# Paged keys and values gathered into DRAM by indexed DMAs, keys transposed in memory, and casts moved between engines

## The chip, the core and the metric

The kernel runs on one core of one Trainium2 chip. The metric is device time in microseconds of one execution; where several runs are given, their median counts. The engines named below are TensorE (PE; its weight loads appear as PEld), VectorE (DVE), ScalarE (ACT), GpSimd (POOL) and SyncE (SP), whose queue issues the DMAs.

## What is computed

Two transformer layers over x of 8 batch rows x 128 tokens x 512 features. The first applies a LoRA weight picked per batch row and a causal attention of 32 heads of 16. The second, which the change touches, attends over pages of a cache and then runs a feed-forward layer with LoRA factors. Cut to the second attention:

```python
q = rope(rmsnorm(x @ Wq, q_norm_w), pos)       # 32 heads of 128
k = rope(rmsnorm(x @ Wk, k_norm_w), pos)       # 8 heads of 128
v = x @ Wv
kc = k_cache[block_table]                      # 16 pages of 32 keys for each batch row: 512 keys
vc = v_cache[block_table]
k_all, v_all = concat([kc, k]), concat([vc, v])        # 640 keys
scores = where(valid, q @ k_all.T * SCALE, -1e30)      # 4 query heads share a key head
x = x + ffn(softmax(scores) @ v_all @ Wo)
```

The page numbers (`block_table`) are inputs, so the rows to be read are known only when the kernel runs.

## The kernel before

Most matrix products are built from split operands: each operand is split into a high part (a cast to the format that TensorE multiplies) and a low part (the rest), and a product is three matmuls, high x high, high x low and low x high.

The first layer is a loop of 75 ticks (`TICKS`), 8 for each batch row. Each engine has its own program and runs the same ticks; semaphores order them. For each batch row SP stores the transposed q and k into DRAM and loads them again in another layout (`store_kT`, `load_kT`, `store_qT`, `load_qT`, L299 to L328), a round trip on which the scores wait. SP also stores four tables and, from tick 50 on, loads the first weights of the second layer.

The second layer runs over 64 groups, 8 key heads (g) x 8 batch rows (b). The order of the work in a group is written out by hand in each engine's program. In group i TensorE does: scores of 4 query heads with a product of the previous group between them; the projections of group i+1 (`proj`); the transposes of the 4 x 128 cached keys of group i+1 (`cached_kT`, L1404, into a PSUM bank); the transposes of the probabilities in 5 chunks of 128 keys (`p2T`, L1451), each followed some steps later by its product with the values (`pv`, L1464 to L1466); the output projection of group i-1 (`wo2`); and the transposes of the next q (`q2T`) and new k (`new_kT`).

Around it: ACT squares the next q and k, takes the exponentials and makes the high parts PT_h, KT_h, QT_h; DVE takes maxima out of PSUM, multiplies by the rope tables (L814 to L820) and makes low parts (PT_l L867, KT_l L830, QT_l L834). DVE also makes V_h (`v_high`, L844) and the high part of the next head's weights (`split_weight`, L783): one 128x768 or 128x512 piece in each of the groups 1 to 56. POOL normalizes the 4 x 640 probabilities (`norm2`, L612), runs a Newton iteration for the inverse root of the norms (`newton`, 3 rounds, L578 to L588, with L597 behind the last), the rope addition (L603) between its first and its second round, the low part of the weights (L572) and of the values (`split_v`, L607). The key scaling on DVE (L825) waits for the last Newton round.

SP loads the cache two groups ahead (`load_cache`, L330): the page numbers go into registers, and 16 DMAs bring one page each, 32 keys of keys and values side by side. Then it loads the next weight piece as soon as POOL is done with the one before. Each of these queues is in order: an instruction that waits holds what stands behind it.

Of the kernel before, what the change touches and what calls it, by code (L numbers as in the profile page):

```python
# [14 lines left out]
P = 128  # L15
B = 8
# [23 lines left out]

N_LORA, RANK = 16, 32
# [9 lines left out]
def build_program(nc, I, out):  # L51

    ctx = ExitStack()
    with ctx:
# [5 lines left out]

        x1_dram = nc.dram_tensor("x1_dram", [B, P, D], F32, kind="Internal").ap()
# [15 lines left out]
        page_ids = sb("page_ids", [1, B * PAGES_ROW], I32)  # L77
# [3 lines left out]
        kv = [sb(f"kv{k}", [P, CACHED // P, 2 * HD2]) for k in range(2)]  # L81
# [75 lines left out]
        sq_junk = s2("sq_junk", [P, R2 + 1, HD2])  # L157
# [9 lines left out]
        PT_l = [s2(f"PT_l{k}", [P, R2 * P], R32) for k in range(3)]  # L167
        OT_h, OT_l = s2("OT_h", [P, R2 * P], R32), s2("OT_l", [P, R2 * P], R32)
# [67 lines left out]

        def sync_program(e):
            lora_regs = [e.alloc_register(f"lora_id{k}") for k in range(B)]
            page_regs = [e.alloc_register(f"page{k}") for k in range(PAGES_ROW)]
# [33 lines left out]
            def load_gate():  # L273
                e.wait_ge(ev("dv_gate0"), 1)
# [30 lines left out]
            def load_kT(b):  # L305
                e.wait_ge(ev("st_kT"), 32 * (b + 1))
                e.wait_ge(ev("dv_zero"), 4)
# [22 lines left out]
            def load_cache(i):  # L330
                g, b = divmod(i, B)
                if i == 0:
                    e.wait_ge(ev("ld_pages"), 16)
# [65 lines left out]
            load_ids()  # L399
            load_x_t(0)  # L400
# [15 lines left out]
            e.dma_start(page_ids[:, :], I["page_ids"]).then_inc(ev("ld_pages"), 16)  # L416
# [8 lines left out]
            for n in range(TICKS):  # L425
# [54 lines left out]
        def pool_program(e):  # L480
# [7 lines left out]
            def constants():  # L488
                e.memset(ident[:, :], 0.0).then_inc(ev("po_setup"), 1)
# [139 lines left out]
            for n in range(TICKS):  # L629
# [16 lines left out]
                if 0 <= k < 2 * C:  # L646
                    split_weight(0, k // 2, k % 2)
# [1046 lines left out]
```

## Time and profile before

| | |
|---|---|
| time, median of 3 runs (lowest to highest) | 1466.09 us (1464.32 to 1469.26) |
| the profiled execution: its time / its span | 1464.43 / 1462.6 us |
| granted TensorE clock, mean | 0.972 |
| PE busy | 1362.3 us (93%) |
| DVE busy | 1000.9 us (68%) |
| POOL busy | 902.0 us (62%) |
| ACT busy | 799.4 us (55%) |
| DMA moved | 116.00 MB, 79 GB/s |

Busy time is what an engine's instructions take, without waits. An engine that is busy most of the time need not set the end: what sets it is the chain of work that ended last, and a stage's own rows tell what that chain waits for there.

### The profile page before, as it was taken

To read this page: it belongs to the slowest core of one execution; us is meant where nothing else is said; L and a number is where in the kernel's file an instruction comes from. 1 tells how busy PE (TensorE), PEld (TensorE's weight loads), DVE (VectorE), ACT (ScalarE), POOL (GpSimd) and SP (SyncE) were. 2 spreads that over 40 slices of the span, in tenths; PEclk is the share of its full clock that TensorE was granted. 3 is DMA by queue.
4 is the path that set the end of the run, shared out by engine and by line. 5 is a ranking of instruction groups with operands and counts; after the bars stand their busy time and mean duration, and the time that the engine had idled before them with its cause. 6 is when DMAs were issued, how large, how long until landed. Compare 5 with 4: busy or idle time off the path is not lost.

```text
span 1462.6 us, 29667 instructions
## 1 busy us (share of the span) xinstructions
PE 1362.3 (93%) x8080; PEld 1159.9 (79%) x8080; DVE 1000.9 (68%) x2845; ACT 799.4 (55%) x2453; POOL 902.0 (62%) x1364
## 2 busy tenths in 40 slices
PE   4667876699999999999999999999999999999999
PEld 3446664588888888888888888888888888888877
DVE  4345745477777777777777777777777777778842
ACT  2447765455555555555555555555555555555531
POOL 3466413367767666777677666766776677667720
PEclk9879997899999999999999999999999999999999
DMA  6644545122222222221222222222222222232113
GB/s 201 181 110 139 145 114 139 53 76 76 68 62 67 69 62 61 66 81 44 77 59 71 63 65 67 66 60 63 66 62 66 65 76 61 61 71 60 36 41 101
DMA packets 103015, 116.00 MB, mean 79 GB/s; under 512 B 26683, under 2 KB 73148, under 8 KB 101828
## 3 DMA queue, kind: packets, MB, share of 16 engines
q1 hardware_dynamic: 102852, 114.11, 28.7%
q8 instruction: 67, 1.10, 0.3%
q14 instruction: 96, 0.79, 0.2%
HBM read 101.44 MB, written 12.58 MB: 78 GB/s over the span
## 4 chain that ended last, share of the span: by engine, by line
PE 74%; POOL 8%; DMA 5%; DVE 4%; issue 4%; SPq 2%; ACT 2%; POOLq 0%; DVEq 0%; ACTq 0%
PE bank L1464 5%; PE pair L1439 5%; PE pair L1440 5%; PE pair L1441 5%; PE bank L1451 5%; PE bank L1466 4%; PE bank L1465 4%; PE bank L1388 4%; PE bank L1389 4%; PE bank L1387 4%; PE pair L1251 3%; PE pair L1253 3%; PE pair L1252 3%; PE bank L1253 2%; PE pair L1451 2%
## 5 line engine op out<-in xcount | busy, mean ns | idle before, releaser
L612 POOL TENSOR_TENSOR prob<-prob,inv 128x640 f32<-128x640 f32 x256 | 315.4, 1254 | 67.6 <-DVE inv L862 60.2
L1131 ACT ACTIVATE prob<-prob,nm 128x640 f32<-128x640 f32 x256 | 212.8, 831 | 174.2 <-DVE nm L853 174.2
L853 DVE CUSTOM_DVE_ANT_0 prob<-pair,key_mask,q_nscale 128x640 f32<-128x640 f32 x256 | 225.4, 883 | 37.7 <-PE pair L1441 34.8
L1138 ACT ACTIVATE PT_h<-bank 128x512 fp32r<-128x512 f32 x214 | 125.4, 597 | 123.7 <-PE bank L1451 123.7
L1439 PE MATMUL pair<-KT_h,QT_h 128*128 128x320 f32 x512 | 159.6, 312 | 1.4 <-DVE xT_l L776 1.4
L1440 PE MATMUL pair<-KT_l,QT_h 128*128 128x320 f32 x512 | 159.1, 311 | 0.0
L1441 PE MATMUL pair<-KT_h,QT_l 128*128 128x320 f32 x512 | 158.9, 310 | 0.0
L867 DVE TENSOR_TENSOR PT_l<-bank,PT_h 128x512 fp32r<-128x512 f32 x214 | 143.3, 684 | 2.3 <-ACT PT_h L1138 1.8
L787 DVE TENSOR_TENSOR VN_l<-bank,VN_h 128x128 fp32r<-128x128 f32 x64 | 18.7, 292 | 173.6 <-ACT VN_h L1110 173.6
L1464 PE MATMUL bank<-PT_h,V_h 128*128 128x512 f32 x256 | 124.2, 485 | 4.3 <-DVE PT_l L867 2.8
L1451 PE MATMUL bank<-ident,prob 128*128 128x128 f32 x856 | 124.7, 272 | 0.0
L603 POOL TENSOR_TENSOR qk<-qk,qk_sin 128x640 f32<-128x640 f32 x64 | 100.2, 1565 | 38.9 <-DVE qk_sin L820 38.9
L1070 ACT ACTIVATE p<-p,nm 128x128 f32<-128x128 f32 x256 | 99.2, 394 | 44.6 <-DVE nm L744 44.5
L578 POOL TENSOR_TENSOR nr_t<-rstd 128x5 f32<-128x5 f32 x192 | 41.3, 215 | 122.8 <-DVE nr_x L801 117.8
L607 POOL TENSOR_TENSOR V_l<-kv,V_h 128x512 fp32r<-128x512 f32 x64 | 83.0, 1296 | 53.3 <-DVE V_h L844 53.3
L1451 PEld LDWEIGHTS bank<-ident,prob 128*128 128x128 f32 x856 | 102.0, 141 | 11.8
L1251 PE MATMUL pair<-wog_h,OT_h 128*128 128x512 f32 x256 | 107.0, 418 | 1.8 <-DVE OT_l L872 1.8
L1439 PEld LDWEIGHTS pair<-KT_h,QT_h 128*128 128x128 f32 x512 | 96.9, 189 | 7.9 <-DVE xT_l L776 1.8
L1104 ACT ACTIVATE sq_junk<-bank 128x128 f32<-128x128 f32 x256 | 67.2, 277 | 63.4 <-PE bank L1389 63.4
L1253 PE MATMUL pair<-wog_h,OT_l 128*128 128x512 f32 x256 | 101.7, 397 | 0.0
L1252 PE MATMUL pair<-wog_l,OT_h 128*128 128x512 f32 x256 | 101.6, 397 | 0.0
L1440 PEld LDWEIGHTS pair<-KT_l,QT_h 128*128 128x128 f32 x512 | 97.0, 189 | 5.6
(211 smaller groups left out, 3955.8 us busy)
## 6 DMA issues: line engine op xcount, KB each, us to landing
kv<-in_kv_cache SPq DMA_DIRECT2D x1024, 32.0 KB, 1.7
tabs<-tabs_dram SPq DMA_DIRECT2D x64, 256.0 KB, 3.5
wst<-in_w_qkv SPq DMA_DIRECT2D x32, 384.0 KB, 3.5
wost<-in_w_o SPq DMA_DIRECT2D x32, 256.0 KB, 3.1
lw_raw<-in_lora_w SPq DMA_DIRECT2D x7, 1024.0 KB, 5.5
qst<-qk_dram SPq DMA_DIRECT2D x48, 128.0 KB, 3.5
xr<-in_x_t SPq DMA_DIRECT2D x8, 256.0 KB, 3.4
qk_dram<-qkT_h SPq DMA_DIRECT2D x8, 256.0 KB, 2.1
```

The source lines that it names most:

```text
L612: e.tensor_tensor(prob[:, h, :], prob[:, h, :], inv2[:, h:h + 1].broadcast_to([P, KEYS]), ALU.mult)\
L853: e.tensor_tensor_reduce(out=prob[:, h, :].rearrange("p (a k) -> p a k", a=2), in0=pair[h % 2][:, :, 0:KEYS // 2], in1=key_mask[:, b, :].r ...
L867: e.tensor_tensor(PT_l[n % 3][:, :], (b6, b7, b2)[n % 3], f32(PT_h[n % 3][:, :]), ALU.subtract)\
L1131: e.activation(prob[:, h, :], prob[:, h, :], ACT.Exp, bias=nm2[:, h:h + 1], scale=-1.0, accum_out=sum2[:, h:h + 1]).then_inc(ev("ac_exp2"), 1)
L1251: e.matmul(o, ah, bh, start=(n == 0), stop=False)
L1252: e.matmul(o, ah, bl, start=False, stop=False)
L1253: last = e.matmul(o, al, bh, start=False, stop=(n == len(pairs) - 1))
L1439: e.matmul(o, QT_h[:, hc], KT_h[:, ks2], start=True, stop=False)
L1440: e.matmul(o, QT_h[:, hc], KT_l[:, ks2], start=False, stop=False)
L1441: last = e.matmul(o, QT_l[:, hc], KT_h[:, ks2], start=False, stop=True)
L1451: last = e.transpose(t[:, P * h:P * (h + 1)], prob[:, h, P * c:P * (c + 1)], ident[:, :])
L1464: e.matmul(b5, vh, PT_h[k][:, :], start=(c == 0), stop=False)
```

## The change

Each layout of the cache is prepared on the host as 4 KB rows, a quarter of a page for one head and one kind (keys with the features ahead of the tokens, so already transposed; values as they are). Inside the kernel, one indirect DMA on POOL (`gather_rows`) collects 128 such rows, one for each page of all 8 batch rows, into SBUF, and SP stores them to `rows_dram` (`store_rows`). 64 of these pieces, 8 for each head, are needed. The first 12 are gathered in the first layer, every third tick from tick 12, staged in the idle `kv` buffers; the other 52 one in each of the groups 0 to 51, staged in `rows_in`. A group's cache load is then two DMAs out of `rows_dram`, one for keys in runs of 128 bytes, one for values.

The transposes of cached keys leave TensorE. KT_h comes from SBUF and not from PSUM, at an earlier place in ACT's order; KT_l moves from DVE to POOL, behind `norm2`. V_h and the high parts of the weights move from DVE to ACT. Some semaphores are merged under one name, the page numbers are loaded at the start, and the squares write into `qk_sin` and not into a buffer of their own. The core of the diff:

```diff
+PIECES = 2 * C
+PIECE = HD2 * PAGE // C
+PIECES1 = 12
...
-        page_ids = sb("page_ids", [1, B * PAGES_ROW], I32)
+        page_ids = sb("page_ids", [B * PAGES_ROW, 1], I32)
...
-        kv = [sb(f"kv{k}", [P, CACHED // P, 2 * HD2]) for k in range(2)]
+        kv = [sb(f"kv{k}", [P, 2, CACHED]) for k in range(2)]
+        kT_in = [t[:, 0, :] for t in kv]
+        v_in = [t[:, 1, :].rearrange("p (c d) -> p c d", c=CACHED // P) for t in kv]
...
-        sq_junk = s2("sq_junk", [P, R2 + 1, HD2])
+        sq_junk = qk_sin[:, :, :, :].rearrange("p h a d -> p h (a d)")
...
+        GATHER_FROM, GATHER_EVERY = 12, 3
+
+        def staged(m):
+            return flat(kv[m % 2][:, :, :]) if m < PIECES1 else rows_in[:, :]
...
             def load_cache(i):
...
-                e.load(page_regs, page_ids[0:1, PAGES_ROW * b:PAGES_ROW * (b + 1)])
-                since(e, "pe_tk", i - 1)
+                rows = slice(PAGES_ROW * b, PAGES_ROW * (b + 1))
+                if b == 0:
+                    gathered = max(PIECES * (g + 1), PIECES1)
+                    e.wait_ge(ev("st_rows0"), 16 * (gathered // 2))
+                    e.wait_ge(ev("st_rows1"), 16 * (gathered // 2))
+                since(e, "ac_kt", i - 1)
+                since(e, "po_kt", i - 1)
+                e.dma_start(kT_in[i % 2].rearrange("p (k t) -> p k t", t=PAGE),
+                            rows_dram[g, 0, rows, :].rearrange("k (d t) -> d k t", t=PAGE)).then_inc(ev(f"ld_kT{i % 2}"), 16)
                 since(e, "po_vl", i - 1)
-                for k in range(PAGES_ROW):
-                    page = e.snap(page_regs[k], min_val=0, max_val=PAGES - 1)
-                    j, c = k % (P // PAGE), k // (P // PAGE)
-                    e.dma_start(kv[i % 2][PAGE * j:PAGE * (j + 1), c, :],
-                                I["kv_cache"][g, bass.ds(page, 1), :, :].rearrange("a p n -> (a p) n"))\
-                        .then_inc(ev(f"ld_kv{i % 2}"), 16)
+                e.dma_start(v_in[i % 2], rows_dram[g, 1, rows, :].rearrange("k (t d) -> (k t) d", d=HD2)
+                            .rearrange("(c p) d -> p c d", p=P)).then_inc(ev(f"ld_kv{i % 2}"), 16)
+
+            def store_rows(m):
+                g, kind, c = m // PIECES, m % PIECES // C, m % C
+                e.wait_ge(ev(f"ld_rows{m % 2}"), 16 * (m // 2 + 1))
+                e.dma_start(rows_dram[g, kind, :, PIECE * c:PIECE * (c + 1)], staged(m))\
+                    .then_inc(ev(f"st_rows{m % 2}"), 16)
...
             load_ids()
+            e.dma_start(page_ids[:, :], I["page_ids"]).then_inc(ev("ld_pages"), 16)
             load_x_t(0)
...
+                m = (n - GATHER_FROM) // GATHER_EVERY - 1
+                if (n - GATHER_FROM) % GATHER_EVERY == 0 and 0 <= m < PIECES1:
+                    store_rows(m)
                 k = n - (8 * (B - 2) + 2)
...
             for i in range(GROUPS):
                 if i + 2 < GROUPS:
                     load_cache(i + 2)
+                m = i + PIECES1
+                if m < PIECES * KV2:
+                    store_rows(m)
...
         def pool_program(e):
...
+            def gather_rows(m):
+                if m == 0:
+                    e.wait_ge(ev("ld_pages"), 16)
+                    e.wait_ge(ev("pe_leff"), 4)
+                since(e, f"st_rows{m % 2}", 16 * (m // 2))
+                if m >= PIECES1:
+                    e.wait_ge(ev(f"st_rows{(m - 1) % 2}"), 16 * ((m - 1) // 2 + 1))
+                e.indirect_dma_start(staged(m), None, I["kv_pages"][:, :],
+                                     bass.IndirectOffsetOnAxis(ap=page_ids[:, :], axis=0),
+                                     element_offset=m * PAGES * PIECE).then_inc(ev(f"ld_rows{m % 2}"), 16)
...
+            def cached_kT_low(i):
+                e.wait_ge(ev("ac_kt"), i + 1)
+                since(e, "pe_s2", 4 * i)
+                e.tensor_tensor(KT_l[:, 0:CACHED], kT_in[i % 2], f32(KT_h[:, 0:CACHED]), ALU.subtract)\
+                    .then_inc(ev("po_kt"), 1)
...
+                m = (n - GATHER_FROM) // GATHER_EVERY
+                if (n - GATHER_FROM) % GATHER_EVERY == 0 and 0 <= m < PIECES1:
+                    gather_rows(m)
...
             phase1_done(e)
+            cached_kT_low(0)
             split_v(0)
             for i in range(GROUPS):
                 for h in range(R2):
                     norm2(i, h)
                 if i + 1 < GROUPS:
+                    cached_kT_low(i + 1)
                     newton(i + 1, (0,))
...
+                if i + PIECES1 < PIECES * KV2:
+                    gather_rows(i + PIECES1)
                 if i + 1 < GROUPS:
                     split_v(i + 1)
...
         def vector_program(e):
...
-                if nxt:
-                    cached_kT_low(i + 1)
-                for piece in split_in[i]:
-                    split_weight(*piece)
...
-                if nxt:
-                    v_high(i + 1)
...
         def scalar_program(e):
...
             def squares(i):
                 since(e, "dv_nr_x", i)
+                since(e, "po_rope", i)
...
             def cached_kT_high(i):
-                e.wait_ge(ev("pe_tk"), i + 1)
+                e.wait_ge(ev(f"ld_kT{i % 2}"), 16 * (i // 2 + 1))
                 since(e, "pe_s2", 4 * i)
-                e.activation(KT_h[:, 0:CACHED], b0, ACT.Copy).then_inc(ev("ac_kt"), 1)
+                e.activation(KT_h[:, 0:CACHED], kT_in[i % 2], ACT.Copy).then_inc(ev("ac_kt"), 1)
...
                 exp2(i, 3)
                 if nxt:
+                    cached_kT_high(i + 1)
                     squares(i + 1)
...
                 pT2_high(i, 1)
-                if nxt:
-                    cached_kT_high(i + 1)
+                for piece in split_in[i]:
+                    split_weight(*piece)
                 pT2_high(i, 2)
...
                 if nxt:
                     new_kT_high(i + 1)
+                    v_high(i + 1)
...
         def tensor_program(e):
...
                     for part in range(3):
                         proj(i + 1, part)
-                    cached_kT(i + 1)
```

## Rows read from the trace of the kernel before

**Rows 1.** Who waited for whom, whole span: total us, times, longest.
```profile
PEld bank L1464 <- DVE PT_l L867: 21.9, 64, 0.5
```
**Rows 2.** Chain of waits around 1000 to 1026 us: start, us, what.
```profile
1000.07 0.44 PE pair L1404 x4
...
1020.65 1.57 POOL qk L603
...
1022.45 0.40 POOL nr_t L581
```
**Rows 3.** Timeline of POOL, groups 0, 17 and 62: start, us, instruction.
```profile
304.17 1.56 POOL L603 TENSOR_TENSOR qk<-qk,qk_sin 128x640 f32<-128x640 f32 x1 [0.60 <-DVE qk_sin L820]
...
307.98 0.32 POOL L597 TENSOR_SCALAR q_nscale<-rstd 128x4 f32<-128x4 f32 x1
...
321.48 1.56 POOL L603 TENSOR_TENSOR qk<-qk,qk_sin 128x640 f32<-128x640 f32 x1 [0.60 <-DVE qk_sin L820]
...
601.41 1.56 POOL L603 TENSOR_TENSOR qk<-qk,qk_sin 128x640 f32<-128x640 f32 x1 [0.60 <-DVE qk_sin L820]
...
605.42 0.32 POOL L597 TENSOR_SCALAR q_nscale<-rstd 128x4 f32<-128x4 f32 x1
...
618.91 1.56 POOL L603 TENSOR_TENSOR qk<-qk,qk_sin 128x640 f32<-128x640 f32 x1 [0.60 <-DVE qk_sin L820]
...
1388.91 1.57 POOL L603 TENSOR_TENSOR qk<-qk,qk_sin 128x640 f32<-128x640 f32 x1 [0.59 <-DVE qk_sin L820]
...
1392.74 0.30 POOL L597 TENSOR_SCALAR q_nscale<-rstd 128x4 f32<-128x4 f32 x1
```
**Rows 4.** Groups of instructions by line and shape: count | busy us, mean ns | idle before.
```profile
L607 POOL TENSOR_TENSOR V_l<-kv,V_h 128x512 fp32r<-128x512 f32 x64 | 83.0, 1296 | 53.3 <-DVE V_h L844 53.3
...
L830 DVE TENSOR_TENSOR KT_l<-pair,KT_h 128x512 fp32r<-128x512 f32 x64 | 43.6, 682 | 0.0
...
L1404 PE MATMUL pair<-ident,kv 128*128 128x128 f32 x256 | 38.4, 272 | 1.3 <-DMA kv<-in_kv_cache 1.3
...
L783 DVE CAST wg_h<-wst 128x768 fp32r<-128x768 f32 x32 | 18.7, 584 | 4.0 <-DMA wst<-in_w_qkv 4.0
```
**Rows 5.** Chain of waits up to 300 us, shares by line.
```profile
by line: DMA qk_dram<-qkT_l 10.7%; issue 10.1%; POOL key_mask L537 5.4%; DMA qk_dram<-qkT_h 4.2%; SPq L313 4.1%; DMA wst<-in_w_qkv 3.9%; SPq L327 3.7%; DMA qst<-qk_dram 3.4%; POOL lw_l L514 3.1%; PE bank L1258 2.2%; PE pair L1364 1.9%; POOL
```
**Rows 6.** Timeline of ACT, one group of the second layer.
```profile
600.08 0.61 ACT L1115 ACTIVATE KT_h<-pair 128x512 fp32r<-128x512 f32 x1
602.78 0.60 ACT L1138 ACTIVATE PT_h<-bank 128x512 fp32r<-128x512 f32 x1 [2.09 <-PE bank L1451]
```
**Rows 7.** Timeline of POOL, end of one group and start of the next.
```profile
605.82 1.84 POOL L572 TENSOR_TENSOR wg_l<-wst,wg_h 128x768 fp32r<-128x768 f32 x1
608.06 1.30 POOL L607 TENSOR_TENSOR V_l<-kv,V_h 128x512 fp32r<-128x512 f32 x1 [0.40 <-DVE V_h L844]
610.32 5.06 POOL L612 TENSOR_TENSOR prob<-prob,inv 128x640 f32<-128x640 f32 x4 [0.96 <-DVE inv L862]
```
**Rows 8.** Timeline of SP, one group of the second layer.
```profile
607.68 0.36 SPq L358 DMA_DIRECT2D wst<-in_w_qkv  x1
...
609.78 8.07 SPq L349 DMA_DIRECT2D kv<-in_kv_cache  x16
```
**Rows 9.** Timeline of SP, first layer, one batch row.
```profile
169.93 0.42 SPq L303 DMA_DIRECT2D qk_dram<-qkT_l  x1
173.12 2.66 SPq L313 DMA_DIRECT2D kbd<-qk_dram  x6
```
**Rows 10.** DMA view: queue total (share of 16 engines), issues with median us to landing.
```profile
q1 hardware_dynamic: 102852, 114.11, 28.7%
...
wst<-in_w_qkv SPq DMA_DIRECT2D x32, 384.0 KB, 3.5
...
tabs_dram<-acc SPq DMA_DIRECT2D x4, 512.0 KB, 4.4
...
kv<-in_lora_b SPq DMA_DIRECT2D x2, 512.0 KB, 5.5
```

More of the change, by code:

```diff
@@ L235, in build_program @@
         FFN_AT = GROUPS - 6
+        GATHER_FROM, GATHER_EVERY = 12, 3
+        def staged(m):
+            return flat(kv[m % 2][:, :, :]) if m < PIECES1 else rows_in[:, :]
+        ZEROED = {"gate": 1, "vp": 4, "kbd, qst": 8}
+        CONSTANT = {"ident 0": 1, "ident": 2, "causal 0": 3, "causal": 4, "iota": 6}
         def sync_program(e):
             lora_regs = [e.alloc_register(f"lora_id{k}") for k in range(B)]
-            page_regs = [e.alloc_register(f"page{k}") for k in range(PAGES_ROW)]
             def load_ids():
@@ L273, in load_gate @@
             def load_gate():
-                e.wait_ge(ev("dv_gate0"), 1)
+                e.wait_ge(ev("dv_zero"), ZEROED["gate"])
                 for j in range(GJ):
@@ L603, in rope @@
                 e.tensor_tensor(qk[:, :, :, :], qk[:, :, :, :], qk_sin[:, :, :, :], ALU.add).then_inc(ev("po_rope"), 1)
+            def gather_rows(m):
[8 more added lines that the diff above has]
+                                     element_offset=m * PAGES * PIECE).then_inc(ev(f"ld_rows{m % 2}"), 16)
             def split_v(i):
-                e.wait_ge(ev("dv_vh"), i + 1)
-                e.tensor_tensor(V_l[:, :, :], kv[i % 2][:, :, HD2:], f32(V_h[:, :, :]), ALU.subtract)\
+                e.wait_ge(ev("ac_vh"), i + 1)
+                e.tensor_tensor(V_l[:, :, :], v_in[i % 2], f32(V_h[:, :, :]), ALU.subtract)\
                     .then_inc(ev("po_vl"), 1)
+            def cached_kT_low(i):
[3 more added lines that the diff above has]
+                    .then_inc(ev("po_kt"), 1)
             def norm2(i, h):
@@ L777, in x1T_low @@
                                 ALU.subtract).then_inc(ev("dv_x1T"), 1)
-            def split_weight(g, c, kind):
-                raw, hi, lo = weight_buffers(g, kind)
-                e.wait_ge(ev(f"ld_wg{kind}"), 16 * (C * g + c + 1))
-                since(e, ("pe_kv", "pe_wo2")[kind], B * (g - 1))
-                e.tensor_copy(hi[:, c, :], raw[:, :]).then_inc(ev(f"dv_wg{kind}"), 1)
             def new_v_low(i):
@@ L839, in new_kT_low @@
                     .then_inc(ev("dv_ktn"), 1)
-            def v_high(i):
-                e.wait_ge(ev(f"ld_kv{i % 2}"), 16 * PAGES_ROW * (i // 2 + 1))
-                since(e, "pe_pv", KC * i - 1)
-                e.tensor_copy(V_h[:, :, :], kv[i % 2][:, :, HD2:]).then_inc(ev("dv_vh"), 1)
             def max2(i, h):
@@ L1125, in new_kT_high, with v_high, split_weight @@
                 e.activation(KT_h[:, CACHED:], b4[:, 0:P], ACT.Copy).then_inc(ev("ac_ktn"), 1)
+            def v_high(i):
+                e.wait_ge(ev(f"ld_kv{i % 2}"), 16 * (i // 2 + 1))
+                since(e, "pe_pv", KC * i - 1)
+                e.activation(V_h[:, :, :], v_in[i % 2], ACT.Copy).then_inc(ev("ac_vh"), 1)
+            def split_weight(g, c, kind):
+                raw, hi, lo = weight_buffers(g, kind)
+                e.wait_ge(ev(f"ld_wg{kind}"), 16 * (C * g + c + 1))
+                since(e, ("pe_kv", "pe_wo2")[kind], B * (g - 1))
+                e.activation(hi[:, c, :], raw[:, :], ACT.Copy).then_inc(ev(f"ac_wg{kind}"), 1)
             def exp2(i, h):
@@ L1204, in scalar_program @@
                     sines()
+                k = n - (8 * (B - 2) + 2) - 2
+                if 0 <= k < 2 * C:
+                    split_weight(0, k // 2, k % 2)
                 if n == STEPS + 4:
@@ L1212, in scalar_program @@
             phase1_done(e)
+            v_high(0)
             for i in range(GROUPS):
@@ L1396, in proj @@
                               for c in range(C)]).then_inc(ev("pe_kv"), 1)
-            def cached_kT(i):
-                if i == 0:
-                    e.wait_ge(ev("ac_q1"), B)
-                e.wait_ge(ev(f"ld_kv{i % 2}"), 16 * PAGES_ROW * (i // 2 + 1))
-                since(e, "dv_s2", 4 * i)
-                for c in range(CACHED // P):
-                    last = e.transpose(b0[:, P * c:P * (c + 1)], kv[i % 2][:, c, 0:HD2], ident[:, :])
-                last.then_inc(ev("pe_tk"), 1)
             def q2T(i):
@@ L1660 @@
     w_o2 = a["L0_cond2_Wo"].reshape(D, KV2, R2, HD2).transpose(1, 3, 2, 0)
-    kv_cache = np.concatenate([a["L0_cond2_k_cache"], a["L0_cond2_v_cache"]], axis=-1)
+    kv_pages = np.stack([a["L0_cond2_k_cache"].transpose(2, 0, 3, 1).reshape(KV2, PAGES, HD2 * PAGE),
+                         a["L0_cond2_v_cache"].transpose(2, 0, 1, 3).reshape(KV2, PAGES, PAGE * HD2)])
     arrays = {
```

55 lines of the change are left out of this document (23 added, 32 removed).

## Prediction

> **What bounds the kernel now.** The span has a first layer (to about 291 us) and 64 groups of the second layer, some 17.4 us each. I read the engine totals first, then the waits, then the chain of waits, then the timelines. TensorE is busy nearly all the time, so the first thought is that whatever is taken from TensorE comes off the end. Two views speak against that. In the waits, TensorE's weight load for L1464 waits 64 times, once per group, for DVE's PT_l [rows 1]. The chain of waits shows what that is [rows 2]: from the end of the projections over POOL's rope pass (L603), two Newton rounds on POOL, the key scaling on DVE (L825) and PT_l to the L1464 of chunk 3. The four cached-key transposes (L1404, 0.44 us per group) lie beside that chain: after the projections and before that L1464 TensorE has work of its own, and gets there early.
>
> How tight this chain holds the group is seen on POOL [rows 3]. Group 0 casts no weights on DVE: from the end of rope to L597 it takes 307.98 - 305.73 = 2.25 us, and the next rope starts 17.31 us after this one. With the 768-column cast on DVE the same stretch takes 605.42 - 602.97 = 2.45 us, and the group 17.50. Chain and group grow by the same 0.2. One Newton instruction that takes 0.20 us elsewhere takes 0.40 there [rows 2], while DVE runs a cast of 0.58 [rows 4]. So the group is that chain, not TensorE's work, and the casts stretch it.
>
> The first layer is bounded by something else: of the chain up to 300 us the largest shares are the stores of q and k to DRAM and SP's issues around them [rows 5], a round trip per batch row in which each transfer waits for the last.
>
> **The change part by part, second layer.** (a) TensorE loses 4 transposes per group, 0.44 x 64 = 28 us of its work [rows 2, 4]. They stand beside the chain, so I price them at 0. What covers them is the Newton chain. Without that cover they would give 28 us.
> (b) DVE loses the low part of the keys (0.68), the cast of values and the weight cast (0.58) [rows 4]. Its waiting was not the bound, except that POOL no longer stands still beside the weight casts. Over 2.25 us each, the 63 stretches from rope to L597 (first and last in [rows 3]) have 10.8 us too much in all. Four groups near the end keep a cast on DVE, for the FFN kernel, and about 1.0 of it. Gain: 9.8 us.
> (c) ACT takes these casts. A 128x512 copy there takes 0.61 [rows 6], 768 columns at most 0.61 x 1.5 = 0.92. The weight cast stands where the K copy left a gap: ACT would next work at 602.78, the K copy ends at 600.69 [rows 6]. The values are cast where ACT waits for DVE. Price 0. If that cover is gone, 0.9 us per group.
> (d) POOL takes the low part of the keys: 128x512 from SBUF, 1.30 as for V_l [rows 4]. It stands behind the four passes over prob, which begin at 610.32 and last 5.06 [rows 7]. Behind it comes one Newton round, half of 2.25 us, and then the rope of 618.91 [rows 3], so that round has to start by 617.8. 610.32 + 5.06 + 1.30 = 616.7 is earlier. Price 0; each us later than that would go into the chain.
> (e) POOL issues an indirect DMA in 52 groups, between the weight pass and V_l, and the passes over prob that TensorE's transposes wait for are queued behind it. Nothing in this trace is such an instruction. From below, a plain issue on SP, 0.36 [rows 8]; from above, 16 page DMAs of 32 rows in 8.07 us [rows 8], so 128 rows in 2.0 us. I take 1.3, nearer the middle, as neither row builds addresses from a list on POOL. Room: 610.32 - 607.66 - 1.30 = 1.36 us [rows 7], less 0.1 for gaps, is 1.25 in groups with the long weight pass and 1.8 in the others. Some 0.5 more is covered by the time that TensorE no longer spends on (a). So 0 up to 1.75 us. Above that half of the excess goes into the group, since a late prob also delays the next one: at 2.0, 0.12 us in half of the groups, 3 us.
> (f) SP loses 14 of 16 issues per group (8.07 us), none of them late. It gains a wait: the store of gathered rows waits for POOL's gather, and behind it on SP stand the next weight load and the next cache load. The weights were issued at 607.68 [rows 8], at once when POOL was through. Now they come after gather, store and 0.4 us of issue. See the first rival. The key load becomes one DMA in runs of 128 bytes, 2048 of them; at the mean of this trace, 28.7% x 16 x 1462.6 us over 102,852 packets = 65 ns [rows 10], that is 8.4 us on 16 engines, at the start of a group, for keys that are first read in the next: price 0 as well.
> (g) At the seam the low part for group 0 (1.3) comes to stand before the first scores, and group 1's keys no longer wait for 16 page DMAs, for which L1404 idled 1.3 [rows 4]. Price 0.
> (h) The list of pages is loaded at SP's start, where SP waits for the LoRA ids (at most 0.4 us), the squares write into qk_sin and so wait for a rope that is a group old, and merged semaphores order the same work: 0.
>
> **First layer.** 12 gathers and 12 stores of 512 KB are added while the round trips run. Gather 2 stands on POOL right before oT_low, which TensorE waits for: 1.3 (0.36 to 2.0). Two stores are issued inside a round trip: 2 x 0.43 = 0.9. A store queued ahead of a critical one delays it: the k store issued at 169.93 was through only at 173.12, when the next step could go, with a load of a LoRA weight ahead of it [rows 9]. A 512 KB store lands in 4.4 us [rows 10], so the delay is between 0 (drained in time) and 4.4. I take 1.5 at three places (one in each of the batch rows 3, 4 and 5), as most of the stores go out while SP waits for DVE anyway: 4.5. Four gathers fall into a round trip on the same DMA engines, 0 to 2.2 us each (half of the 4.4), taken 0.5: 2.0. The first weight casts sit in a chain from load to split and are 0.2 longer on ACT, four times: 0.8. Sum 9.5 us, bounds 1 and 26.
> By the Trainium skill, page "DMA: Bandwidth & Descriptors", section "Issuing engines are not separate DMA queues", transfers issued by POOL run on the same 16 engines as SP's and interleave, so the gathers give no free second path; no row here shows a transfer from POOL, and by the page's 436 GB/s each would hold all of them for 1.2 us, 4.8 us in place of the 2.0 (an estimate).
>
> **Sum.** -9.8 + 9.5 = -0.3 on the profiled execution of 1464.4 us (span 1462.6 and 1.8 around it). That execution lies 1.7 below the median of the runs shown, so on the median 1466.1 - 0.3, rounded 1466.
>
> **Rivals.** 1. Weights late (slower). If gather and store take long, ACT waits for the weights and holds PT_h and QT_h, which are in the chain. Gather issued at 607.7, landing L later; then store and weight issue 0.4 each, some 2 us of store drained and 3.5 for the weights [rows 10]: there at about 614 + L. ACT can begin its 0.9 as late as 620.3 - 0.9 = 619.4 (602.78 and a group of 17.5, [rows 6]). So it decides from L = 5.5 us. Loads and stores of 512 KB land 4.4 to 5.5 after the issue [rows 10], 1 us more for POOL's own issue: 5.4 to 6.5, on both sides of the point. At 6.2, 0.7 us in 24 long-weight groups, 17 us: 1483. For it: the rows. Against it: the 5.5 was a load in the crowded first layer. By the Trainium skill, same page, "Anatomy of one DMA - SWDGE (gpsimd) path", such a transfer takes 2.0 us and bytes / 436 GB/s, here 3.2 us (an estimate), which would leave the weights in time.
> 2. POOL becomes the bound: an issue of 3 us costs (3 - 1.75) / 2 = 0.6 or 0.35 per group, 26 us in 52 groups: 1492.
> 3. TensorE's time counts after all, because the chain gives way: 28 us less, with 9.5 paid: 1447. For it, engine totals; against it, TensorE's own work, 17.5 less the 0.34 that it waits at L1464 [rows 1], is 17.2 us, and even group 0 does not come down to it [rows 3].
> 4. The first layer hides what is added: 1457.
> 5. It hides nothing, 25 us: 1482, as each 512 KB store delays a round trip.
> That the change does not do what it says could show only as transposes still on TensorE; the code has none.
>
> **How the numbers follow.** Forecast 0.48 (own range 1458 to 1474), rival 1 0.12, rival 2 0.08, rival 3 0.12, rival 4 0.10, rival 5 0.10. A measurement here tells about 0.3%, 4.4 us, from no change. Of the forecast's 0.48, 0.30 lies within that, 0.09 on each side. Faster: 0.12 + 0.10 + 0.09 = 0.31. Same 0.30. Slower: 0.30 + 0.09 = 0.39. The range 1450 to 1490 leaves out rival 3, part of rival 2 and tails, about 0.2.
>
> **What would show it.** Right: rope to L597 at 2.25 us in all groups and groups at 17.3; the wait at L1464 grown to about 0.6 us per group with DVE's PT_l as its releaser; the second layer starting about 10 us later. Wrong: groups under 17.2 (rival 3), POOL without idle time and prob waited for by TensorE (rival 2), ACT waiting for wst (rival 1), SP waiting for gathered rows in front of the q and k stores (rival 5).

## The result, and the profile after

The changed kernel takes 1480.24 us (median of 4 runs, 1478.05 to 1482.99) where the kernel before takes 1467.46: ratio 1.009, 95% interval 1.0063 to 1.0118. It is slower by 0.9%; the forecast was no change, 1466, with a range of 1450 to 1490.

The page of the profiled execution: busy times.

```profile
PE 1352.2 (92%) x7824; PEld 1135.6 (77%) x7824; DVE 915.7 (62%) x2653; ACT 876.5 (59%) x2581; POOL 1039.8 (70%) x1492
```

The span went from 1462.6 to 1477.2 us, 14.6 more. TensorE is busy 10 us less and GpSimd 138 us more, and neither number says where the 14.6 us are. GpSimd's timeline does: the rope pass (L632, before the change L603) comes once per group.

```profile
305.34 1.55 POOL L632 TENSOR_TENSOR qk<-qk,qk_sin 128x640 f32<-128x640 f32 x1 [0.58 <-DVE qk_sin L867]
...
328.64 1.55 POOL L632 TENSOR_TENSOR qk<-qk,qk_sin 128x640 f32<-128x640 f32 x1 [0.60 <-DVE qk_sin L867]
...
347.25 1.56 POOL L632 TENSOR_TENSOR qk<-qk,qk_sin 128x640 f32<-128x640 f32 x1 [0.60 <-DVE qk_sin L867]
...
606.53 1.56 POOL L632 TENSOR_TENSOR qk<-qk,qk_sin 128x640 f32<-128x640 f32 x1 [0.60 <-DVE qk_sin L867]
...
610.35 0.32 POOL L626 TENSOR_SCALAR q_nscale<-rstd 128x4 f32<-128x4 f32 x1
...
612.18 1.04 POOL L641 DMA_INDIRECT rows_in<-in_kv_pages,page_ids  x1
...
1403.43 1.56 POOL L632 TENSOR_TENSOR qk<-qk,qk_sin 128x640 f32<-128x640 f32 x1 [0.59 <-DVE qk_sin L867]
```

The ropes of groups 0, 2 and 63 cut the span in four. The same ropes before the change start at 282.74 (shown below), 321.48 and 1388.91 [rows 3].

| stretch | before | after | difference | forecast |
|---|---|---|---|---|
| first layer, to the rope of group 0 | 282.74 | 305.34 | +22.60 | +9.5 |
| seam, rope 0 to rope 2 | 38.74 | 41.91 | +3.17 | 0 |
| groups 2 to 63 | 1067.43 | 1056.18 | -11.25 | -9.8 |
| from the last rope to the end | 73.69 | 73.77 | +0.08 | 0 |

In the second layer nearly everything came as forecast. From the end of rope (608.09) to L626 at 610.35 it is 2.26 us, and the median group takes 17.29 us. The gather, which no row of before showed, holds GpSimd for 1.04 us, and in this group the prob pass still waits 0.69 us for VectorE behind it; in the 27 groups that have a gather behind the long weight pass, 0.13 us of idle time is left there. The waits for TensorE show where the transposes' time went (total us, times, longest):

```profile
PEld pair L1449 <- issue: 33.2, 64, 0.6
...
PEld bank L1500 <- DVE PT_l L905: 22.0, 63, 0.5
```

The wait in front of L1500, formerly L1464, is what it was, 22.0 against 21.9 us [rows 1]. New is 33.2 us in front of L1449, the transposes of q, 0.52 us per group. The chain of waits shows what this is:

```profile
1009.02 0.47 PE bank L1500
...
1021.56 1.59 POOL qk L632
1023.15 0.14 issue
1023.29 0.63 PE pair L1449 x4
```

TensorE stands ready and takes L1449 0.14 us after rope ends. The 0.44 us of a group that the transposes took has become a wait for rope.

In the first layer the chain of waits of both kernels runs through the same transfers. Before (batch row 4; then the first rope and the first scores):

```profile
146.58 1.63 DMA qk_dram<-qkT_l
...
150.94 2.10 DMA qk_dram<-qkT_h
...
154.80 4.29 DMA qk_dram<-qkT_l
...
282.74 1.54 POOL qk L603
...
290.90 0.63 PE pair L1439
```

After (gather 0; the k, q and q stores of batch row 3; q of row 4; k of row 5; then the seam):

```profile
111.74 4.60 DMA kv<-in_kv_pages,page_ids
...
119.84 6.57 DMA qk_dram<-qkT_l
...
129.59 2.92 DMA qk_dram<-qkT_h
...
134.31 5.35 DMA qk_dram<-qkT_l
...
157.23 4.80 DMA qk_dram<-qkT_h
...
181.15 6.28 DMA qk_dram<-qkT_l
...
313.67 1.27 POOL KT_l L653
...
315.08 0.61 PE pair L1475
```

A store of k that was through after 1.6 to 3.8 us (batch rows 3 to 6) takes 6.57 and 6.28 here, and the q stores 2.92, 5.35 and 4.80. For a count over batch rows 3 to 6 I take SP's time from the issue of a store to the first load that waits for it, three per batch row: 36.4 us before, 52.6 after. SP also waits for gathers in front of its row stores, with q and k queued behind (total us, times, longest), which was the prediction's sign of rival 5:

```profile
SPq L373 <- DMA kv<-in_kv_pages,page_ids: 20.9, 3, 14.7
```

At the seam the first scores (L1475) come 9.74 us after rope 0, before 8.16: GpSimd's KT_l stands between the last low part of x and them.

The DMA view has the new transfers (issues: count, KB where known, median us to landing):

```profile
q0 software_dynamic: 9216, 33.56, 6.9%
...
rows_dram<-kv SPq DMA_DIRECT2D x12, 512.0 KB, 5.6
...
rows_in<-in_kv_pages,page_ids POOLq DMA_INDIRECT x52, 4.3
...
kv<-in_kv_pages,page_ids POOLq DMA_INDIRECT x12, 5.0
```

A gather lands in 4.3 us in the second layer and 5.0 in the first, a row store in the first layer in 5.6. All 64 gathers took 6.9% of 16 engines' 1477.2 us, 1.6 us of all engines each. The prediction's two estimates for a gather, 3.2 us to land and 1.2 us of all engines, were both too low.

### The profile page after: what moved, and what is told of

It is laid out like the page before. It is cut to its first block, busy times and chain, and to the rows that moved or that the text cites. A ratio compares the mean times of both kernels' runs of the same rounds, so it can differ in the third digit from the quotient of the medians.

```text
span 1477.2 us, 26334 instructions
## 1 busy us (share of the span) xinstructions
PE 1352.2 (92%) x7824; PEld 1135.6 (77%) x7824; DVE 915.7 (62%) x2653; ACT 876.5 (59%) x2581; POOL 1039.8 (70%) x1492
## 4 chain that ended last, share of the span: by engine, by line
PE 77%; DMA 8%; POOL 5%; issue 3%; DVE 3%; SPq 3%; ACT 1%; POOLq 0%; DVEq 0%; ACTq 0%
PE bank L1500 6%; PE bank L1487 6%; PE pair L1475 5%; PE pair L1477 5%; PE pair L1476 5%; PE bank L1502 5%; PE bank L1501 5%; PE bank L1432 4%; PE bank L1434 4%; PE bank L1433 4%; PE pair L1296 4%; PE pair L1298 4%; PE pair L1297 4%; DMA qk_dram<-qkT_l 3%; PE pair L1487 3%
## 5 line engine op out<-in xcount | busy, mean ns | idle before, releaser
L1475 PE MATMUL pair<-KT_h,QT_h 128*128 128x320 f32 x512 | 159.7, 312 | 2.8 <-POOL KT_l L653 2.8
L1500 PE MATMUL bank<-PT_h,V_h 128*128 128x512 f32 x256 | 124.5, 486 | 4.2 <-DVE PT_l L905 4.2
L632 POOL TENSOR_TENSOR qk<-qk,qk_sin 128x640 f32<-128x640 f32 x64 | 100.2, 1566 | 38.1 <-DVE qk_sin L867 38.1
L834 DVE TENSOR_TENSOR VN_l<-bank,VN_h 128x128 fp32r<-128x128 f32 x64 | 18.6, 291 | 171.8 <-ACT VN_h L1138 171.8
L1475 PEld LDWEIGHTS pair<-KT_h,QT_h 128*128 128x128 f32 x512 | 97.0, 189 | 8.7 <-issue 3.2
L797 DVE CUSTOM_DVE_ANT_0 p<-bank,causal 128x128 f32<-128x128 f32 x256 | 58.7, 286 | 71.0 <-PE bank L1372 70.9
L1502 PE MATMUL bank<-PT_h,V_l 128*128 128x512 f32 x256 | 101.6, 397 | 0.0
L1501 PE MATMUL bank<-PT_l,V_h 128*128 128x512 f32 x256 | 101.5, 397 | 0.0
```

What stands on the lines that cost most here:

```text
L1475: e.matmul(o, QT_h[:, hc], KT_h[:, ks2], start=True, stop=False)
L1500: e.matmul(b5, vh, PT_h[k][:, :], start=(c == 0), stop=False)
L1501: e.matmul(b5, vh, PT_l[k][:, :], start=False, stop=False)
L1502: e.matmul(b5, vl, PT_h[k][:, :], start=False, stop=(c == KC - 1)).then_inc(ev("pe_pv"), 1)
```

## Experiments

Theory after the result: the second layer is as forecast, and gathers and row stores collide with the round trips of q and k. Rivals: other edits of the first layer cost the time; GpSimd's instruction costs it and not the transfer; the second layer's gain is TensorE's. The edits are shown shortened; a comment in them says whose program a line stands in.

**Neither gathers nor row stores in the first layer.** Both calls in the tick loops left out; the keys and values of head 0 and the keys of head 1 are loaded from an input in page order.

```diff
-                    store_rows(m)      # SP, first layer
-                    gather_rows(m)     # POOL, first layer
```

> The changed kernel without the 12 gathers and the 12 row stores of the first layer; the keys and values of head 0 and the keys of head 1 are loaded, in the same form, from an input that holds rows in page order, so those two heads attend over the wrong rows. In the changed kernel the first rope of the second layer on GpSimd starts at 305.3 us, before the change at 282.7. If gathers and stores are what delays the first layer, it starts at 283 to 286 here and the time is 1480.2 - 20 = about 1460. Rival: the delay comes from the other edits of the first layer (page list loaded at the start, weight casts on ScalarE): then the rope stays above 295 and the time above 1470.

1458.92 us, ratio 0.9945 (0.9927 to 0.9963). First rope at 290.78, outside the stated 283 to 286; but the first k store (its low part) of this execution is at 31.95 (26.53 before; 26.5 to 32.3 in all executions read here), and from there to rope it is 258.8 us, before 256.2, after 277.0. In the four executions with the first layer of before it is 256.2 to 259.4, so the other edits of the first layer cost nothing that stands out of this scatter. Gathers and stores are the loss: without them the changed kernel is faster than the one before.

**Gathers only.**

```diff
-                    store_rows(m)      # SP, first layer
+                since(e, f"ld_rows{m % 2}", 16 * (m // 2))   # gather m waits for gather m - 2
```

> The changed kernel with the 12 gathers of the first layer but without their 12 row stores (SyncE neither stores nor waits for gathered rows there; the wrong rows are read for the same two heads as in the kernel with neither). Theory 1, the stores cost: they stand in SyncE's queue ahead of the q and k transfers, and SyncE waits for gathers on their account; then first rope at 284 to 289 and 1460 to 1464 us. Theory 2, the gathers cost, through DMA engines that the q and k round trips need: first rope at 295 to 303 and 1470 to 1478 us.

1473.10 us, ratio 1.0036 (1.0016 to 1.0056), first rope 300.72: theory 2. GpSimd issues two gathers, at 151.92 and 153.24, and the chain right behind them has a q store of 5.47 us and a q load of 5.17:

```profile
151.92 1.02 POOL L641 DMA_INDIRECT kv<-in_kv_pages,page_ids  x1
```

```profile
154.72 5.47 DMA qk_dram<-qkT_h
...
166.72 5.17 DMA qst<-qk_dram
```

**Row stores only.**

```diff
-                    gather_rows(m)     # POOL, first layer
-                e.wait_ge(ev(f"ld_rows{m % 2}"), 16 * (m // 2 + 1))   # for m < 12
```

> The changed kernel with the 12 row stores of the first layer, but without the 12 gathers in front of them: stale rows are stored, without a wait, at the same ticks. Theory 1, the stores themselves cost, ahead of q and k in the queue: first rope at 298 to 304 and 1473 to 1479 us. Theory 1b, it is SyncE's wait for gathered rows and not the store: first rope at 284 to 290 and 1460 to 1465 us. Theory 2, the gathers' transfers cost: 284 to 292, 1460 to 1468.

1470.56 us, ratio 1.001 (0.999 to 1.0031), first rope 295.42: between the theories. Stores cost as well: against the kernel with neither, on the same chip, 11.6 us by the medians, the gathers 14.2. By the ratios, against 0.9945, the stores cost 10 us, the gathers 13 and both together 21 (1.009): in time the two nearly add.

**Small gathers.** As many instructions, 16 elements of each row:

```diff
-                e.indirect_dma_start(staged(m), None, I["kv_pages"][:, :],
+                few = 16 if m < PIECES1 else PIECE
+                e.indirect_dma_start(staged(m)[:, 0:few], None, I["kv_pages"].rearrange("n (a b) -> (n a) b", b=few),
```

> The kernel with the 12 gathers of the first layer and no row stores there, with each of these gathers cut to 16 elements of each of its 128 rows: as many instructions on GpSimd, 8 KB in place of 512 KB each (head 0 and the keys of head 1 are read from page order, as there). With full gathers the time was 1473.1, with neither gathers nor stores 1458.9. Theory 1, the 512 KB transfers take DMA time from the round trips of q and k: 1459 to 1462 us, q_h store to the next load at 2.1 us again in the batch rows 4 and 5 (5.48 and 3.62 with full gathers). Theory 2, the instruction on GpSimd (about 1 us) delays what stands behind it there: 1470 to 1473.

1464.00 us, ratio 0.9988 (0.9964 to 1.0012): between the two theories. A part of the gathers' cost goes with the bytes and a part stays with the instructions. By the ratios 7 of the 13 us go and 6 stay; by the trace (first k store to rope 0: 273.7 with full gathers, 261.1 with small ones, 258.8 with neither) 12.6 go and 2.3 stay. The same two transfers as above:

```profile
154.48 2.12 DMA qk_dram<-qkT_h
...
163.76 3.56 DMA qst<-qk_dram
```

2.12 in place of 5.47, 3.56 in place of 5.17. SP's waits over batch rows 3 to 6, in one table (summed before rounding):

| first layer has | wait for k, q high, q low | sum, us |
|---|---|---|
| kernel before | 11.4 + 8.8 + 16.2 | 36.4 |
| neither | 10.6 + 9.2 + 17.1 | 37.0 |
| small gathers | 10.5 + 8.6 + 16.7 | 35.7 |
| gathers only | 10.8 + 13.4 + 17.8 | 42.1 |
| stores only | 13.9 + 11.1 + 17.1 | 42.2 |
| both (the change) | 19.4 + 14.5 + 18.7 | 52.6 |
| both, in pairs (below) | 18.6 + 10.1 + 17.1 | 45.8 |

Executions of one first layer differ: the sum is 36.4 to 39.3 in the four with the first layer of before and 48.8 to 54.3 in the seven with both. In this count each alone adds some 5 us and both add 14 to 16. It is not the whole cost: alone the gathers cost 13 us and the stores 10, so a good part of either lies outside these waits, and where was not taken apart.

With both, GpSimd waits for stores before a gather (17.2 us in two waits in the waits view) and SP for gathers before a store. And k's stores come through right behind the load of a LoRA weight, 1 MB, that SP issues ahead of them. The DMA view has its median landing before, with both, and with both in pairs (next experiment):

```profile
lw_raw<-in_lora_w SPq DMA_DIRECT2D x7, 1024.0 KB, 5.5
...
lw_raw<-in_lora_w SPq DMA_DIRECT2D x7, 1024.0 KB, 6.2
...
lw_raw<-in_lora_w SPq DMA_DIRECT2D x7, 1024.0 KB, 7.9
```

In batch rows 3, 4 and 5 it lands 5.5, 5.3 and 5.9 us after its issue before, 7.8, 6.2 and 8.9 with both, 7.9, 9.0 and 8.6 in pairs, and in all of these k's store is through 0.4 to 1.7 us behind it. With the gathers alone it is 5.6 to 5.8, and k's waits stay at 10.8.

**Pairs between the round trips.**

```diff
+        GATHER_AT = {8 * j + 13: j for j in range(PIECES1 // 2)}
+        STORE_AT = {min(8 * j + 20, STEPS - 5): j for j in range(PIECES1 // 2)}
```

> The changed kernel, complete, with the first layer's 12 pieces moved: two gathers at ticks 13, 21, ... 53, after GpSimd's LoRA split, and their two stores at ticks 20, 28, ... 52 and 59, behind the loads of q and no longer between a store of q or k and the load that follows it. Theory (it is collisions with the round trips that cost): first rope 8 to 18 us earlier than 305, time 1462 to 1472. Rival (the traffic costs wherever it stands, as the first layer's DMA engines have no room): time 1476 to 1484.

1473.54 us, ratio 1.0061 (1.0039 to 1.0083). The first rope was expected 8 to 18 us earlier and is at 307.62; from the first k store it is 275.5 us against 277.0. The place matters for some 4 us of the 21 by the ratios, 7 by the medians; q's waits came down, k's did not, as the load of the LoRA weight ahead of k now meets the gathers. So the time lies between theory and rival, and that most of the traffic's cost comes wherever it stands is not excluded.

**Casts on ScalarE alone, in the kernel before.**

```diff
-                    split_weight(*piece)   # VectorE, groups 1 to 56
+                    split_weight(*piece)   # ScalarE, behind PT_h of chunk 1
```

> The kernel before with one edit: the casts of the second layer's weights (groups 1 to 56) move from VectorE to ScalarE. Transposes, page loads and the first layer stay. Theory (the group is the chain over rope, Newton rounds and PT_l, which the casts stretch): all groups near 17.3 us, rope end to L597 at 2.25 us, time 1467.5 - 9.8 = about 1458. Rival (the second layer of the changed kernel got faster because TensorE has fewer transposes): within 2 us of 1467. Second rival (ScalarE's casts come late and hold PT_h): above 1467, up to 0.9 us per group more.

1460.57 us, ratio 0.9954 (0.9938 to 0.997). GpSimd's timeline, rope and L597:

```profile
602.87 1.57 POOL L603 TENSOR_TENSOR qk<-qk,qk_sin 128x640 f32<-128x640 f32 x1 [0.60 <-DVE qk_sin L820]
...
606.69 0.30 POOL L597 TENSOR_SCALAR q_nscale<-rstd 128x4 f32<-128x4 f32 x1
```

Rope end to L597 is 2.25 us, the group 17.34, and groups 2 to 63 take 1060.0 us, 7.4 less than before, where 9.8 were expected.

**Casts back on VectorE, in the changed kernel.** The same edit the other way.

> The changed kernel with one part undone: the second layer's weight casts are back on VectorE, between the low parts of the probabilities, as before the change. Theory (the second layer gained because VectorE's casts no longer stretch the Newton rounds on GpSimd): groups back at 17.4 to 17.5 us where a cast stands, rope end to L626 at 2.31 to 2.45 us, time 1480.2 + 10 = about 1490. Rival (the gain is TensorE's, by the transposes that are gone): groups stay near 17.3 and the time within 3 us of 1480.

1495.85 us, ratio 1.0212 (1.0166 to 1.0257); groups 2 to 63 take 1071.1 us, 15.0 more.

```profile
600.75 1.56 POOL L632 TENSOR_TENSOR qk<-qk,qk_sin 128x640 f32<-128x640 f32 x1 [0.59 <-DVE qk_sin L867]
...
604.76 0.32 POOL L626 TENSOR_SCALAR q_nscale<-rstd 128x4 f32<-128x4 f32 x1
...
618.24 1.57 POOL L632 TENSOR_TENSOR qk<-qk,qk_sin 128x640 f32<-128x640 f32 x1 [0.60 <-DVE qk_sin L867]
```

2.45 us from rope to L626, the group 17.49. Without any transposes of cached keys the second layer is slower than before the change, so its gain is not TensorE's. The casts cost 15.0 us here, where 10 were expected, and 7.4 in the kernel before. The trace has both in the Newton rounds: over 63 groups the stretch from rope's end to L626 (L597) is 14.1 us longer here than in the changed kernel, and 9.0 longer in the kernel before than with its casts on ScalarE. Why the same casts stretch them more here stays open.

**Four transposes more, in the changed kernel.**

```diff
+                    more_transposes(i + 1)   # TensorE, behind proj: 4 x 128x128 into b0
```

> The changed kernel with four transposes per group put back on TensorE behind the projections, into the bank that they filled before; nothing reads what they write. Theory (transposes lie beside the chain; what they took has become TensorE's wait for rope in front of L1449, 0.52 us per group, 33 us in all): groups stay at 17.28 us, that wait falls by about 0.44 us per group, the time stays at 1480 within 3 us. Rival (TensorE's time counts): 0.44 x 64 = 28 us more, 1508.

1484.82 us, ratio 1.0156 (1.0104 to 1.0207; its interval overlaps that of the change). That is 4.6 us more than the change by the medians, 10 by the ratios, where 3 at most were expected and the rival has 28. In the trace groups 2 to 63 take 1059.3 us, 3.1 more than 1056.2, where 28 us of work were added. The waits:

```profile
PEld bank L1508 <- DVE PT_l L906: 17.1, 64, 0.4
...
PEld pair L1457 <- issue: 2.7, 3, 1.7
```

The wait for rope fell from 33.2 to 2.7 us. The seam got 2.1 us shorter (39.78 against 41.91). The windows show the clock there (us, busy of PE, PEld, DVE, ACT, POOL, granted clock, DMA share, GB/s). The changed kernel:

```profile
324.00:328.00 4.00, 2.74 (x25) 2.50 (x23) 1.90 (x8) 3.15 (x14) 3.01 (x6) 1.00 0.00 0
...
332.00:336.00 4.00, 4.00 (x18) 3.30 (x18) 2.21 (x5) 1.72 (x4) 1.65 (x4) 0.74 0.24 81
```

With the transposes, where the rope of group 1 comes 1.84 us later (330.48 against 328.64):

```profile
328.00:332.00 4.00, 1.93 (x13) 1.24 (x10) 3.93 (x12) 1.57 (x3) 2.56 (x7) 1.00 0.00 0
...
332.00:336.00 4.00, 3.82 (x23) 3.09 (x24) 2.50 (x6) 1.96 (x4) 2.96 (x11) 1.00 0.02 6
```

In the changed kernel the granted clock is 0.74 of the 2.4 GHz level between 332 and 336 us (a part of it at 1.2 GHz), and from 324 to 328 TensorE had been busy for 2.74 of 4 us. With the transposes the clock stays, though TensorE is busy for only 1.93 of 4 us from 328 to 332. So its idle time alone does not tell when the clock falls, and the reason stays open. That the transposes decide it is shown by all the traces: from the rope of group 1 to that of group 2 the mean granted clock is 0.91 in the eleven kernels without them (18.1 to 19.1 us) and 1.00 in the five with them (17.1 to 17.6). This is 1.3 of the 2.1 us. The other 0.8 lie between the ropes of groups 0 and 1 (22.50 us at a mean clock of 0.85, against 23.30 at 0.75), and are not the transposes': the run with pairs above and the one with a Newton round less below have 22.51 at 0.85 without them.

**KT_l of group 0 ahead of the end of the first layer.**

```diff
+            cached_kT_low(0)
             phase1_done(e)
-            cached_kT_low(0)
```

> The changed kernel with GpSimd's low part of the keys of group 0 taken ahead of the wait for the end of the first layer, and not behind it. Theory (1.3 us of the 3.2 us lost at the seam is that instruction, between the last low part of x and the first scores): from rope of group 0 to the first scores 8.2 to 8.5 us in place of 9.74; time 1479. The other part (group 1 at 18.6 us) stays. Rival: the first scores wait for something else, 9.5 or more.

1476.71 us, ratio 1.0096 (1.008 to 1.0111): too small for the total by the ratio, but the chain shows it, 8.29 us from rope to scores in place of 9.74:

```profile
304.69 1.53 POOL qk L632
...
312.98 0.64 PE pair L1475
```

**Tests of the chain.** Three runs were to shorten it or take a product off it. One Newton round less:

```diff
-                    newton(i + 1, (1, 2))
+                    newton(i + 1, (2,))
```

> The changed kernel with the second of the three Newton rounds left out in groups 1 to 63 (the inverse roots get less exact): rope end to L626 is 1.1 us shorter. Theory (with the casts gone the group is still bound by that chain, by 0.24 us per group ahead of the next bound, TensorE's wait for rope): groups go from 17.28 to about 17.04 us and no further, time 1480 - 15 = 1465. Rival (something else bounds the group by now): within 0.05 us of 17.28, 1477 to 1480.

And VectorE's PT_l of chunk 3 ahead of the key scaling, in two kernels:

```diff
-                    scale_k(i + 1)
                 pT2_low(i, 3)
+                    scale_k(i + 1)      # and on TensorE new_kT behind pv(i, 3)
```

> The kernel before with the second layer's weight casts on ScalarE, and with one more edit: VectorE makes PT_l of chunk 3 before it scales the key, and TensorE transposes the new key behind the product of chunk 3, so that this product no longer stands behind the Newton rounds. With the casts alone groups take 17.34 us and TensorE waits 0.26 us per group in front of that product. Theory: groups at 17.1 to 17.2 us, time 1460.6 - 9 to 15 = 1446 to 1452. Rival (the scores of the next group then wait for the new key as long): 17.3 and 1459 to 1461.

> The changed kernel with the same edit of the order (PT_l of chunk 3 ahead of the key scaling, the new key's transpose behind the product of chunk 3). Theory: the wait in front of L1500 goes (0.24 us per group), the next bound is rope for TensorE's L1449, groups at about 17.04 us, time 1480 - 15 = 1465. Rival (the next scores wait for the new key): 17.28 and 1480.

All three got slower: 1514.03 us (ratio 1.0353, 1.0327 to 1.0378), 1528.44 (1.0438, 1.0423 to 1.0452) and 1550.46 (1.0588, 1.0572 to 1.0604). Neither theory nor rival had that. The key scaling on VectorE, as a group of lines in the kernel with the casts alone, then in the one with the order changed:

```profile
L825 DVE TENSOR_SCALAR qk<-qk,rstd 128x128 f32<-128x128 f32 x64 | 17.8, 279 | 0.6 <-POOL rstd L588 0.5
```

```profile
L825 DVE TENSOR_SCALAR qk<-qk,rstd 128x128 f32<-128x128 f32 x64 | 80.6, 1259 | 0.1
```

And one of them in the timelines of VectorE and GpSimd:

```profile
1017.80 1.08 DVE L825 TENSOR_SCALAR qk<-qk,rstd 128x128 f32<-128x128 f32 x1
```

```profile
1017.50 1.30 POOL L572 TENSOR_TENSOR wog_l<-wost,wog_h 128x512 fp32r<-128x512 f32 x1
```

The scaling takes 0.28 us where it comes just ahead of GpSimd's weight pass, and 1.26 on average behind it: here it ends at 1018.88, the pass at 1018.80. With one Newton round less it is the same (0.91 on average), since GpSimd is then through before VectorE gets to the scaling.

By the Trainium skill, page "SBUF — State Buffer", section "Who interferes with whom", GpSimd's port pair is also VectorE's second one, and for operations such as tensor_scalar in a two-port mode whoever issues first keeps it for the whole instruction. The trace agrees: in these three kernels 56 to 60 of the 64 scalings start during such a pass, and each of them ends 0.08 to 0.09 us behind its end. The groups 2 to 63 grew by 0.5, 1.1 and 1.1 us each, the scaling by 0.6, 1.0 and 1.1 on average. So these runs do not test the chain. Two more take the scaling out of VectorE's queue:

```diff
+                    scale_k(i + 1)   # ScalarE: activation Copy, scale=rstd, between PT_h of chunks 3 and 4
-                    scale_k(i + 1)   # VectorE
```

> The changed kernel with the key scaling moved from VectorE to ScalarE, between PT_h of chunks 3 and 4; all three Newton rounds stay. PT_l of chunk 3 then no longer stands behind the Newton rounds on VectorE, and VectorE has no instruction left that a weight pass of GpSimd can hold. Theory (the group is bound by rope, Newton rounds, scaling and PT_l): the wait in front of L1500 goes, groups fall from 17.28 to 17.04 to 17.1 us, time 1480 - 11 to 15 = 1465 to 1469. Rival (the group has another bound by now, and the two kernels with a shorter chain were slower for that reason): 17.25 or more, 1478 to 1482.

> The kernel before with the second layer's weight casts on ScalarE (1460.6 us, groups of 17.34) and the key scaling moved to ScalarE as well, between PT_h of chunks 3 and 4. Transposes, page loads and the first layer are those of before. Theory: TensorE's wait of 0.26 us in front of the product of chunk 3 goes, groups at 17.1 to 17.2 us, then bound by TensorE's own work; time 1447 to 1453. Rival (another bound): 17.3 and 1458 to 1462.

The changed kernel: 1477.34 us, ratio 1.0089 (1.0057 to 1.012), groups of 17.23. The kernel before: 1453.06 us, ratio 0.9921 (0.9895 to 0.9946), groups of 17.28 in place of 17.34. In the chain of the former the wait in front of the product of chunk 3 (here L1501) is gone, and two small ones have come at the scores (0.20 and 0.31 in place of 0.15):

```profile
1010.33 0.23 PE bank L1501
...
1011.45 0.20 PE pair L1476
...
1011.94 0.31 PE pair L1476
```

The theory had 17.04 to 17.1 us for the first and 17.1 to 17.2 for the second, the rival 17.25 or more and 17.3: both came out near the rival. So that wait was real, but 0.06 us a group is all it gave: the next bound lies that near. The kernel before with casts and key scaling on ScalarE beats both kernels, by 0.8% and, by the two ratios, 1.7%.

## Why the prediction was wrong, step by step

- **What bounds the group** held in its main point. 28 us of transposes were worth 3.1 us, by putting them back; a group of 17.28 us, and 2.25 us from rope, were forecast and came. Wrong was where TensorE's free time would show: not in front of PT_l, where 0.6 us were forecast and 0.34 stayed, but as a wait for rope at q's transposes. A second bound stood close behind the first: the runs with the scaling on ScalarE put it at 0.06 us a group.
- **Casts (b)** were put at -9.8 us; alone they gave 7.4. With 3.1 for the transposes that is 10.5 of the 11.25 that the groups lost; put back into the changed kernel they cost 15.0, so this split holds only from the kernel before.
- **Gather on GpSimd (e)**: 1.3 us assumed, 1.04 measured, within the room. **Weights late (rival 1)**: in the group shown, the gather is issued at 612.18 and SP issues the weights behind it at 616.42, before the 5.5 us from which it would decide; median landing 4.3. **GpSimd bound (rival 2)**: it still waits for VectorE, but by 0.13 us only in the groups with the long weight pass.
- **The seam (g)**, priced at 0, cost 3.2 us. Some 1.1 is the low part of the keys (rope 0 to rope 1 at a mean clock of 0.84 to 0.85: 22.51 with it in front of the scores, 21.42 before, 21.40 with it early), which the text saw in front of the first scores and yet left without a price; it stood behind the end of the first layer, where nothing covers it. The other 2.1 are TensorE's lower clock, 0.8 ahead of the rope of group 1 and 1.3 behind it.
- **The first layer** is the step that failed: +9.5 forecast, +22.6 measured, 1.8 of it ahead of the first k store, where executions scatter by 5.8, and 20.8 behind it. The mis-sized term is the delay of the round trips by row stores and gathers, 4.5 + 2.0 = 6.5 us. It measured 16.2 (52.6 - 36.4) in SP's waits, near the upper end of its bounds, 3 x 4.4 + 4 x 2.2 = 22. "Most of the stores go out while SP waits for DVE anyway" held for eight of the twelve row stores, which had landed 1.8 to 7.3 us before the next store or load of k or q was issued. But eight gathers, not four, were under way together with transfers of k or q; SP itself waited 20.9 us for gathers in front of its stores; and the load of a LoRA weight ahead of k's stores grew from 5.9 to as much as 8.9 us. How the cost divides between these was not taken apart. The prediction's sentence on the Trainium skill, page "DMA: Bandwidth & Descriptors", section "Issuing engines are not separate DMA queues", gave 4.8 us for the gathers' share in place of 2.0, an estimate for four gathers. Alone the gathers lengthened SP's waits by 5.1 us, and the time by 13: nearer than 2.0, and still too low.
- The time came out where **rival 5** had it (1482, chance 0.10): the first layer hides almost nothing, and its sign, SP waiting for gathered rows, came. Its reason named the stores; the gathers cost as much. Part of the nearness is luck: it had no loss at the seam.

Forecast and measurement differ by 22.6 - 9.5 = 13.1, 3.2 and -11.25 + 9.8 = -1.4, together 14.9: -0.3 became +14.6.

## What to carry to other kernels

An addition of transfers to a stage that consists of DMA round trips is priced at the upper end of its bounds: ask of each added transfer which transfers it will be under way with, those that stand ahead of a round trip in the queue included, and not only whether its queue is idle when it is issued. When work is taken from the busiest engine, look for what it waits for at its next two or three instructions, for here the second bound stood 0.06 us behind the first. The gain of a bundle can come from its smallest part: the casts alone, with no gather, gave 0.5%, and with the key scaling 0.8%.

## What was not expected of the hardware

- A 128x128 scaling on VectorE, SBUF to SBUF, takes 0.28 us ahead of a GpSimd pass of 1.3 to 1.8 us and 1.26 on average when it starts behind its beginning; a shortened chain became 33 us slower for that (groups 2 to 63: 1089.2 against 1056.2).
- Taking 0.44 us of transposes per group from TensorE lowered its granted clock at the seam: 0.91 on average from the rope of group 1 to that of group 2 in all eleven kernels without them, 1.00 in the five with them, a difference of 1.3 us. TensorE's idle time in front of it does not tell the two apart.
- Twelve gathers and twelve row stores of 512 KB each, in the first layer, cost 13 and 10 us of time alone and 21 together, though most of the stores had landed before the next transfer of k or q was issued.
